# Both scan directions of a bidirectional state-space layer read one copy of the normalised rows

### What is the reference?

```python
fwd = _mamba(x, f_in_w, f_conv_w, ...)
bwd = _mamba(jnp.flip(x, axis=1), r_in_w, r_conv_w, ...)
return fwd + jnp.flip(bwd, axis=1)

def _mamba(x, in_w, conv_w, conv_b, xproj_w, dt_w, dt_b, A_log, Dp, out_w):
    xz = jnp.einsum('bld,ed->ble', x, in_w)
    xc, z = jnp.split(xz, 2, axis=-1)
    xprev = jnp.pad(xc, ((0, 0), (1, 0), (0, 0)))[:, :-1]
    xc = jax.nn.silu(xprev * conv_w[:, 0] + xc * conv_w[:, 1] + conv_b)
    dbc = jnp.einsum('bld,ed->ble', xc, xproj_w)
    dt = jax.nn.softplus(jnp.einsum('blr,dr->bld', dbc[..., :R], dt_w) + dt_b)
    ...
    # h = exp(dt * A) * h + dt * B * xc;  y = h . C, token after token
    y = y * jax.nn.silu(z)
    return jnp.einsum('bld,ed->ble', y, out_w)
```

### What was edited?

Before, each image had two tiles of normalised rows, `hf` for the forward and `hb` for the backward direction. In each, one half of the partitions holds a token and the other half its predecessor in that direction, so four transfers of 64 rows of about 3.1 KB fill them. Since the predecessor in one direction is the successor in the other, the new kernel loads only `hf` (its two halves are the rows shifted by one column) and reads it backwards with the two halves of the weights exchanged. The first token of each direction has no predecessor; it comes from a column of its own, filled by a transfer of 64 single elements for each direction, whose other half is zero. `conv` gets a one-column matmul for each direction and leaves that column out of its first chunk. Two packed weights have their halves exchanged for the backward direction on the host.

```diff
-        hf = sb("hf", [128, TP])
-        hb = sb("hb", [128, TP])
+        hf = sb("hf", [128, TP + 1])
...
                 sp.dma_start(hf[0:64, 0:TC], hn_d[page, rows, 1:TP]).then_inc(hfb_in, 16)
-                sp.dma_start(hf[64:128, 1:TC], hn_d[page, rows, 1:TC]).then_inc(hfb_in, 16)
-                sp.dma_start(hb[0:64, 0:TC], hn_d[page, rows, 0:TC]).then_inc(hfb_in, 16)
-                sp.dma_start(hb[64:128, 0:NT], hn_d[page, rows, 1:TC]).then_inc(hfb_in, 16)
+                sp.dma_start(hf[64:128, 0:TC], hn_d[page, rows, 0:TC]).then_inc(hfb_in, 16)
+                sp.dma_start(hf[0:64, TC:TC + 1], hn_d[page, rows, 1:2], allow_slow_non_contiguous=True).then_inc(hfb_in, 16)
+                sp.dma_start(hf[64:128, TC + 1:TC + 2], hn_d[page, rows, NT:TC], allow_slow_non_contiguous=True).then_inc(hfb_in, 16)
...
             def rows_of(d, f, size):
-                return hf[:, f:f + size] if d == 0 else hb[:, NT - f::-1][:, 0:size]
+                return hf[:, f:f + size] if d == 0 else hf[:, NT - f::-1][:, 0:size]
...
                 pe.wait_ge(S["bc"], img("bc", m, 0))
+                for d in range(2):
+                    nc.tensor.matmul(ps[64 * d:64 * d + 64, BG, 0:1], wconv[:, d, :], hf[:, TC + d:TC + d + 1],
+                                     start=True, stop=True)
                 for a, (at, size) in enumerate(CHUNKS):
+                    skip_one = 1 if a == 0 else 0
                     for d in range(2):
-                        mm = nc.tensor.matmul(ps[64 * d:64 * d + 64, BG + a, 0:size], wconv[:, d, :],
-                                              rows_of(d, at, size), start=True, stop=True)
+                        mm = nc.tensor.matmul(ps[64 * d:64 * d + 64, BG + a, skip_one:size], wconv[:, d, :],
+                                              rows_of(d, at + skip_one, size - skip_one), start=True, stop=True)
...
-            nc.vector.memset(hf[64:128, 0:1], 0.0)
-            nc.vector.memset(hb[64:128, NT:TC], 0.0)
+            nc.vector.memset(hf[0:64, TC + 1:TC + 2], 0.0)
+            nc.vector.memset(hf[64:128, TC:TC + 1], 0.0)
...
+    cw[:, 1] = cw[::-1, 1]
...
+    inz[:, 1] = np.roll(inz[:, 1], D, axis=0)
```

### Where does the old version spend its time?

One profiled execution on the slowest core, in us unless ns is written; L12 is line 12 of the kernel. 1 busy time (PEld: TensorE's weight loads), 2 busy tenths in 40 slices (PEclk: granted clock), 3 DMA queues, 4 the chain that ended last, 5 costly groups with the idle time before them and its releaser, 6 DMA issues. The chain is left out here.

```text
span 1920.1 us, 29361 instructions
## 1 busy us (share of the span) xinstructions
PE 1464.2 (76%) x7485; PEld 554.5 (29%) x7485; DVE 1449.9 (76%) x2231; ACT 1365.0 (71%) x1759; POOL 1004.5 (52%) x713
## 2 busy tenths in 40 slices
PE   5777726767777767777777777777499999999998
PEld 2333301222222222222222222222144444334343
DVE  3434206988999989989999999897277776777767
ACT  2666627878887987798789878886175676666666
POOL 2222046788778877887788788777221111111111
PEclk8889857998999899999999999899698898899889
DMA  4222019999999999999999999999165555556555
GB/s 136 76 84 80 38 59 228 247 241 250 238 248 240 251 236 246 243 245 252 246 248 244 248 244 249 236 254 247 48 215 176 197 194 178 192 194 195 192 187 194
DMA packets 132446, 384.60 MB, mean 200 GB/s; under 512 B 18656, under 2 KB 55456, under 8 KB 132128
## 3 DMA queue, kind: packets, MB, share of 16 engines
q10 hardware_dynamic: 37440, 209.28, 45.8%
q1 hardware_dynamic: 94944, 174.72, 31.0%
HBM read 329.19 MB, written 44.47 MB: 195 GB/s over the span
## 5 line engine op out<-in xcount | busy, mean ns | idle before, releaser
L716 POOL TENSOR_TENSOR cps<-dap,bcs 128x785 f32<-128x785 f32 x256 | 475.7, 1858 | 213.1 <-ACT dap L898 209.9
L1072 DVE TENSOR_TENSOR_SCAN ps<-dap,ps 128x786 f32<-128x786 f32 x256 | 458.7, 1792 | 61.0 <-ACT dap L895 60.3
L812 PE MATMUL ps<-chs,wsb 128*64 128x512 f32 (+1 forms) x1024 | 438.7, 555 | 39.1 <-ACT yall L967 38.1
L818 PE MATMUL ps<-cps,wdel 128*64 128x512 f32 (+1 forms) x1040 | 444.1, 554 | 1.4 <-ACT yall L967 1.4
L895 ACT ACTIVATE dap<-dts,aneg 128x786 f32<-128x786 f32 x257 | 243.0, 945 | 114.4 <-DMA dts<-dts_d 97.7
L1365 ACT ACTIVATE hid<-ps,wsb 128x588 f32<-128x588 f32 x257 | 185.9, 749 | 178.4 <-PE ps L1291 178.0
L1205 POOL TENSOR_TENSOR xn<-cene,rse 128x294 f32<-128x294 f32 x68 | 49.9, 755 | 444.7 <-ACT rse L1354 444.7
L1052 DVE TENSOR_TENSOR ps<-ps,bcs 128x786 f32<-128x786 f32 x257 | 247.4, 962 | 31.9 <-PE ps L749 31.5
L749 PE MATMUL ps<-stack,selbc 96*128 96x512 bf16 (+1 forms) x516 | 138.5, 352 | 151.3 <-DVE chs L1087 126.0
L1087 DVE TENSOR_TENSOR chs<-ps,bcs 128x785 f32<-128x785 f32 x256 | 247.4, 966 | 0.0
L898 ACT ACTIVATE dap<-dts,aneg 128x786 f32<-128x786 f32 x257 | 240.4, 935 | 0.0
(11 more groups left out here) (174 smaller groups left out, 2354.3 us busy)
## 6 DMA issues: line engine op xcount, KB each, us to landing
dts<-dts_d ACTq DMA_DIRECT2D x260, 786.0 KB, 11.2
cb<-comb_d SPq DMA_DIRECT2D x264, 294.0 KB, 5.3
dts_d<-dtsb SPq DMA_DIRECT2D x17, 786.0 KB, 10.8
hx<-h_d SPq DMA_DIRECT2D x72, 147.0 KB, 3.9
stack<-halves SPq DMA_DIRECT2D x204, 49.1 KB, 11.4
h_d<-osb SPq DMA_DIRECT2D x102, 98.0 KB, 18.0
xin<-x_dram SPq DMA_DIRECT2D x16, 588.0 KB, 5.3
out_dram<-oute SPq DMA_DIRECT2D x64, 147.0 KB, 5.2
```

The lines of the kernel that those rows point to most:

```text
L716: tt(cp[t % 8][:, :], dap[k][:, 1, 0:TC], bcs[par][:, d, 1, 0:TC], ALU.mult)\
L812: return nc.tensor.matmul(ps[0:64, BY + a, 0:size], lhs, ch[t % 2][:, at:at + size], start=(t % NJ == 0), stop=(t % NJ == NJ - 1))
L818: return nc.tensor.matmul(ps[64:128, BY + a, 0:size], wdel[t // QJ % 2][:, 64 * j:64 * j + 64], cp[t % 8][:, at:at + size], start=(j == 0) ...
L1072: nc.vector.tensor_tensor_scan(x, dap[k][:, 0, :], x, 0.0, ALU.mult, ALU.add)\
```

### How fast was the old version?

| what | before |
| --- | --- |
| time, median of 3 runs | 1909.74 us (1902.61 to 1922.02) |
| time of the profiled execution | 1921.89 us |
| its span in the profile | 1920.1 us |
| TensorE busy | 1464.2 us (76%) |
| VectorE busy | 1449.9 us (76%) |
| ScalarE busy | 1365.0 us (71%) |
| GpSimd busy | 1004.5 us (52%) |
| moved by DMA | 384.60 MB, 200 GB/s over the span |
| `conv` matmuls in the trace | 263.4 to 1338.2 us |

### What did the forecast say?

Full DMA queues were taken to hold up VectorE through its waits for the decays. Saving 0.7 to 1.5 us in each of 16 images makes 11 to 24 us, of which 15 was taken: 1895 us, range 1877 to 1914.

### Faster or slower?

The kernel now needs 0.73% less time.

The changed kernel took 1893.39 us (median of 10 runs, 1886.73 to 1900.54) against 1909.66 us for the kernel before (median of 10 runs, 1902.61 to 1922.02), timed side by side. The ratio is 0.9927, with a 95% interval of 0.9900 to 0.9954: about 16 us faster.

The account below looks back on a forecast made before the run.

Parts of the forecast that it names:

- What a long packet costs: On the DMA queues: 0.19 us per 3.1 KB packet, so 128 cost each of 16 engines 1.5 us an image.
- What a single element costs: On the DMA queues: 128 added 4-byte packets at 0.10 us each give back up to 0.8 us an image.
- The fear that 64 of them gather on one engine: Single elements delay step sizes some 6 us twice an image; about 3 us remains, 1958 us; slower by over 1%: chance 0.10.
- The forecast 0.7 to 1.5 us: Queue time saved in each image: the long packets' 1.5 us less up to 0.8 us for the short ones.
- What of it arrives: At VectorE's wait for the decays, about 3.9 us an image: the saving is smaller, so most of it should arrive.
- It let the gain run to 24 us: Whole kernel: the queue time saved over 16 images makes 11 to 24 us, of which 15 was taken.
- What was said to be free: On TensorE: two one-column matmuls fall into its 107.3 us of waits for VectorE; later landing of rows costs nothing.
- The later landing of the rows: The changed row loads: landing later costs nothing, since a whole half image lies between the load and its use.

### Why was the prediction right, and where a step of it failed?

The forecast was 1895 us for a measured 1893.39 us. The main cause of the outcome is the one that it named: 0.4 MB of transfers less in each image, on DMA engines that the step sizes (ScalarE's queue) and the stacked inputs (the scan inputs that TensorE spreads over the states, SyncE's queue) also need. With only these two transfers left out of the kernel before, for all images but the first, it took 1896.52 us beside 1912.57 us (ratio 0.993); with them put back into the changed kernel, into a tile that nobody reads, it took 1909.98 us (0.999). Keeping the later tiles at their old SBUF addresses changed nothing that can be seen (0.992).

**What a long packet costs.** The prediction took 0.19 us for a packet of 3.1 KB, worked out between two queue means, and 1.5 us of each engine's time in an image. Leaving the transfers out freed 1.9 us of each engine's time, some 0.23 us for each of the 128 rows. The term was about a fifth too small.

**What a single element costs.** It was priced at up to 0.10 us, the mean of a queue whose packets hold 1.8 KB, for up to 0.8 us an image. Leaving the single elements out freed 0.012 us a packet, 0.1 us an image, and the time stayed the same (1892.27 us, ratio 0.991). The fear that 64 of them gather on one engine and hold the step sizes back is not borne out. This is the term that was most mis-sized. For the whole change the first queue's time fell by 537 us, 1.9 us of each engine in each of 18 loads; the other queue took 104 us longer for the same packets, which leaves 1.5 us. The forecast 0.7 to 1.5 us was thus at or below what was freed.

**What of it arrives.** This step failed, although its sum came out near. The prediction read VectorE's wait of 52.0 us for the decays (the tiles that ScalarE makes from the step sizes and the scans read), between 400 and 1300 us, as the work of the full queues: 3.9 us in each image of some 67 us (an image took 64.5 us, which changes little), far more than the saving, so that most of the saving should arrive there. Most of that wait is not the queues' doing: 45.5 us stayed after the change, and 45.7 us stayed with the rows loaded for the first image alone, where ScalarE waits just 4.6 us for step sizes. Some 36 us of it stand ahead of one scan in each image, that of tile 7 (34.2 to 36.8 us in all eight profiles, with and without the transfers), and in the timeline of the changed kernel they are ScalarE's own work (ScalarE, then VectorE):

```profile
821.36 1.28 ACT L917 ACT_TABLE_LOAD   x1 [0.31 <-POOL fin L692]
822.65 0.83 ACT L917 ACTIVATE gate<-ps 128x785 f32<-128x785 f32 x1
...
823.50 1.28 ACT L1026 ACT_TABLE_LOAD   x1
824.79 0.95 ACT L898 ACTIVATE dap<-dts,aneg 128x786 f32<-128x786 f32 x1
```

```profile
825.78 1.80 DVE L1075 TENSOR_TENSOR_SCAN ps<-dap,ps 128x786 f32<-128x786 f32 x1 [2.77 <-ACT dap L898]
```

Two loads of activation tables and the gate's activation stand ahead of the decays, and VectorE waits 2.77 us. (No run took the table loads away, so that they are the reason is read from the timeline and not tested.) What late step sizes had cost VectorE stands ahead of tile 3's scan: 14.7 us before and 4.3 us after, about 1 us an image before where the prediction had 3.9. The rest of the gain came by a route that the prediction did not have: the stacked inputs landed earlier, TensorE's wait for them fell from 23.7 to 1.9 us, and VectorE's wait for TensorE from 12.4 to 2.9 us.

How the gain divides between the two routes is not shown. These figures come from one of the slowest executions before and the fastest after. Over all profiles, the three kernels with the two transfers have 9.0 to 14.7 us ahead of tile 3's scan and the four without them, which still load the other rows, 3.4 to 7.2 us; for TensorE VectorE waits 7.1 to 12.4 us with them and 2.9 to 9.2 us without, which overlap. The two waits for DMA themselves do not overlap: 60.9 to 93.0 us against 20.1 to 47.2 us for the step sizes, 12.7 to 23.7 us against 1.9 to 7.0 us for the stacked inputs.

**Where the gain ends.** Of the 1.5 to 1.9 us of queue time an image, 1.3 us reached the image time in the two profiles before and after (64.5 to 63.2 us) and about 1.0 us the medians (16.3 us over 16 images). The prediction freed too little and let most of it arrive; that the two errors nearly cancelled, 15 us beside 16.3, is luck. It let the gain run to 24 us; with the rows loaded for the first image alone the time was 1894.78 us and an image still took 63.2 us, so as far as these runs can tell the changed kernel has already taken nearly all that these transfers could give.

**What was said to be free.** The two one-column matmuls of an image are. The timeline of the changed kernel, TensorE:

```profile
799.01 0.23 PE L760 MATMUL ps<-hf,wconv 128*64 128x1 f32 x4
799.09 1.52 PE L765 MATMUL ps<-hf,wconv 128*64 128x511 f32 x8
801.21 0.49 PE L748 MATMUL ps<-stack,selbc 96*128 96x512 bf16 x2 [0.59 <-DVE chs L1090]
```

They put the matmuls of 511 columns off by 0.08 us, and TensorE waits 0.59 us for VectorE right behind them. From 400 to 1300 us its wait for VectorE rose from 107.3 to 140.0 us, so it has more time to spare than before. The later landing of the rows was free too: they landed 16.2 us after their issue at the latest, and in that stretch TensorE has no wait for them.

The transfers that were dropped stood on SyncE's queue and the step sizes on ScalarE's. The Trainium skill, page "DMA: Bandwidth & Descriptors", section "Issuing engines are not separate DMA queues", says that transfers run on the same 16 DMA engines and interleave whichever engine started them. The trace agrees: the step sizes' median time from issue to landing went from 11.2 to 10.5 us with 0.4 MB an image less on the other queue, and to 9.3 us with 0.8 MB less.

### What carries over to other kernels?

When several streams share full DMA engines, look for a copy that can be had by reading one tile in two ways; a few single-element transfers to mend the edges are cheap (here 0.1 us of each engine's time an image, against 1.9 us for the rows). To size such a gain, don't take the wait of the bottleneck engine for the last engine in the chain as the transfers' doing: follow single waits back through the timeline, leave out the part that recurs in every image at the same tile, and look for a second route by which the same queue reaches that engine. And take the time from many runs: two profiles, one before and one after, can differ by more than the change is worth (here by 35.2 us of span, where the medians differ by 16.3 us).

### What did the runs show of the hardware?

- A DMA share of 1.03 does not say that the queues hold anything up. It was 1.03 before and after, and 1.02 without any row loads, where the step sizes were waited for 4.6 us in place of 93.0 us and the traffic in the window from 800 to 1000 us had fallen from 248 to 236 GB/s. The step sizes' landing times (11.2, 10.5, 9.3 us) and the waits told them apart; over all profiles the landing took 11.0 to 11.3 us with the two transfers and 10.5 to 10.7 us without them.
- Packets of 4 bytes took 0.012 us each, from the times of all such packets with and without the single elements, beside 0.23 us for rows of 3.1 KB. The Trainium skill, page "DMA: Bandwidth & Descriptors", section "Specifications", gives 512 B as the least transfer for full rate. The trace agrees in so far as the short packets cost some 40 times as much by the byte, but 128 elements an image could not be seen in the time.
